# Attention blocks 8 to 13 on 64x64 tiles of TensorE's array, with two output banks

## What was changed

From block 8 on, the scores of a unit are four matmuls in place of two: for each half of the 128 keys and each image a tile of 51 rows x 64 columns. The values are four matmuls in place of two: for each half of the keys and each image a tile of 64 rows x 64 columns; the two halves of the keys are summed in two banks, `turn_ps[:, 0]` and `turn_ps[:, 1]`. Pairs of units give way to single ones: scores of u+2, then values of u. ScalarE copies both banks after the first exponential of the next block, and GpSimd adds the two halves (`sum_halves`). The first values of a block wait for that copy. The sample goes into bank 0 of VectorE's accumulators `acc_ps`, once they have been read, and VectorE takes its maximum at unit 1, ahead of its first sum.

```diff
+QUARTERS_FROM = BLOCKS + 1
+KH = KT // 2
+SAMPLE_EARLY, SHIFT_EARLY = 4, 1
+def in_quarters(a):
+    return a >= QUARTERS_FROM
...
-    return {"sample": 4, "shift": 6, "invert": 9}
+    return {"sample": SAMPLE_EARLY, "shift": SHIFT_EARLY, "invert": 9}
...
-        self.o = sb("o", [128, 2, BP])
+        self.o = sb("o", [128, 2, 2, BP])
...
+    def sample_of(self, Q):
+        a = Q - 1
+        return self.acc_ps[:, 0, :] if in_quarters(a) else self.prep_of(max(a, 0))
...
+                if in_quarters(a):
+                    for k in range(2):
+                        for i in range(2):
+                            rows = slice(STACK * i, STACK * i + KROWS)
+                            mm = pe.matmul(mem.s_ps[KH * k:KH * k + KH, u % 2, i, 0:BP],
+                                           mem.fg[rows, 0, col + KH * k:col + KH * k + KH], g[rows, :],
+                                           start=True, stop=True)
+                    mm.then_inc(s["scores_done"], 1)
+                    return
...
-                    after(pe, s["o_copied"], a - 1)
+                    after(pe, s["o_copied"], a if in_quarters(a) else a - 1)
...
+                if in_quarters(a):
+                    for k in range(2):
+                        keys = slice(KH * k, KH * k + KH)
+                        for i in range(2):
+                            ch = slice(CH * i, CH * i + CH)
+                            mm = pe.matmul(mem.turn_ps[ch, k, 0:BP], mem.h[keys, q, m, ch],
+                                           mem.p[keys, (a * FULL + m) % SLOTS, i, :],
+                                           start=(m == 0), stop=(k == 1 and m == FULL - 1))
+                    mm.then_inc(s["pv_done"], 1)
+                    return
...
-                    pe.wait_ge(s["o_copied"], a)
-                    sample(Q, bank)
+                    if in_quarters(a):
+                        pe.wait_ge(s["dve_sums"], SUMS.joined[a - 1])
+                    else:
+                        pe.wait_ge(s["o_copied"], a)
+                    sample(Q, mem.sample_of(Q))
...
-            for u in range(done, total_units, 2):
+            for u in range(done, QUARTERS_FROM * UNITS, 2):
                 pair(u)
+            made = u + 3
+            for u in range(QUARTERS_FROM * UNITS, total_units):
+                if made < u + 2 < total_units:
+                    scores(u + 2)
+                weighted(u)
+                beside(u)
...
+                if in_quarters(a):
+                    act.activation(mem.o[:, a % 2, :, :], mem.turn_ps[:, :, 0:BP], ACT.Copy, scale=mem.gamma[:, :], **check)\
+                        .then_inc(s["o_copied"], 1)
+                    return
...
-                if a >= 1 and m == 1:
+                if a >= 1 and m == (0 if in_quarters(a) else 1):
                     keep_o(a - 1)
...
-                bank = mem.prep_of(max(B - 1, 0))
+                bank = mem.sample_of(B)
...
+            def sum_halves(a):
+                o = mem.o[:, a % 2, :, :]
+                pool.wait_ge(s["o_copied"], a + 1)
+                pool.tensor_tensor(o[:, 0, :], o[:, 0, :], o[:, 1, :], ALU.add).then_inc(s["o_summed"], 1)
+                pool.wait_ge(s["o_summed"], a - QUARTERS_FROM + 1)
+
             def finish(a):
+                if in_quarters(a):
+                    sum_halves(a)
```

More of the change, by code:

```diff
@@ L261, in den_ps @@
     def den_ps(self):
-        return self.prep_of(LAST)
+        return self.s_ps[:, 0, 0, :]
+    def sample_of(self, Q):
+        a = Q - 1
+        return self.acc_ps[:, 0, :] if in_quarters(a) else self.prep_of(max(a, 0))
 def made_fg(made):
@@ L359, in attention @@
                        "sampled max_read shifted g_turned queries_kept queries_sent features_sent scores_done exp_done pv_done dve_sums pool_sums o_copied den_done "
-                       "den_folded den_summed den_out den_in rden_out rden_in inverted scaled out_made summed checked half_scaled half_made judged counted extra_done extra_kept out_stored_0 out_stored_1")
+                       "den_folded den_summed den_out den_in rden_out rden_in inverted o_summed scaled out_made summed checked half_scaled half_made judged counted extra_done extra_kept out_stored_0 out_stored_1")
         block = ctx.enter_context(nc.Block())
@@ L594, in weighted @@
                 if m == FULL:
-                    pe.matmul(mem.o_of(a)[:, 0:BP], mem.h[:, q, m, :], mem.p_left[:, :], start=False, stop=True)\
+                    to = mem.turn_ps[:, 0, :] if in_quarters(a) else mem.o_of(a)
+                    pe.matmul(to[:, 0:BP], mem.h[:, q, m, :], mem.p_left[:, :], start=False, stop=True)\
                         .then_inc(s["pv_done"], 1)
+                    return
[8 more added lines that the diff above has]
+                    mm.then_inc(s["pv_done"], 1)
                     return
@@ L608, in last_denominators @@
                     pe.wait_ge(s["blocks_set"], 3)
-                pe.wait_ge(s["o_copied"], LAST)
+                pe.wait_ge(s["exp_done"], total_units)
                 pe.matmul(mem.den_ps()[:, 0:BP], mem.block_ones[:, :], mem.p_left[:, :], start=True, stop=False)
@@ L630, in pair @@
                 for v in (u, u + 1):
-                    if v < total_units:
+                    if v < QUARTERS_FROM * UNITS:
                         weighted(v)
                 for v in (u, u + 1):
-                    if v < total_units:
+                    if v < QUARTERS_FROM * UNITS:
                         beside(v)
@@ L745, in keep_o @@
                         act.wait_ge(s["gamma_loaded"], 16)
-                act.activation(mem.o[:, a % 2, :], mem.o_of(a)[:, 0:BP], ACT.Copy, scale=mem.gamma[:, :], **check)\
+                if in_quarters(a):
+                    act.activation(mem.o[:, a % 2, :, :], mem.turn_ps[:, :, 0:BP], ACT.Copy, scale=mem.gamma[:, :], **check)\
+                        .then_inc(s["o_copied"], 1)
+                    return
+                act.activation(mem.o[:, a % 2, 0, :], mem.o_of(a)[:, 0:BP], ACT.Copy, scale=mem.gamma[:, :], **check)\
                     .then_inc(s["o_copied"], 1)
@@ L1059, in finish_last @@
                 dve.wait_ge(s["inverted"], ALL + 1)
-                dve.wait_ge(s["o_copied"], ALL)
+                dve.wait_ge(s["o_summed"], ALL - QUARTERS_FROM)
                 dve.wait_ge(s["out_made"], LAST)
-                dve.tensor_tensor(mem.scaled[:, cols], mem.o[:, LAST % 2, cols], mem.rden[:, cols], ALU.mult)\
+                dve.tensor_tensor(mem.scaled[:, cols], mem.o[:, LAST % 2, 0, cols], mem.rden[:, cols], ALU.mult)\
                     .then_inc(s["half_scaled"], 1)
@@ L1166, in finish @@
                 after(pool, s["out_made"], a)
-                pool.tensor_tensor(mem.scaled[:, :], mem.o[:, a % 2, :], mem.rden[:, :], ALU.mult)\
+                pool.tensor_tensor(mem.scaled[:, :], mem.o[:, a % 2, 0, :], mem.rden[:, :], ALU.mult)\
                     .then_inc(s["scaled"], 1)
@@ L1204, in _ @@
                 finish(a - 1)
+            sum_halves(LAST)
             cols = slice(0, HALF)
             pool.wait_ge(s["inverted"], ALL)
-            pool.wait_ge(s["o_copied"], ALL)
             pool.wait_ge(s["out_made"], LAST)
-            pool.tensor_tensor(mem.scaled[:, cols], mem.o[:, LAST % 2, cols], mem.rden[:, cols], ALU.mult)\
+            pool.tensor_tensor(mem.scaled[:, cols], mem.o[:, LAST % 2, 0, cols], mem.rden[:, cols], ALU.mult)\
                 .then_inc(s["scaled"], 1)
```

## The computation

```python
x = conv_general_dilated(x, k * mask, padding='SAME', feature_group_count=64) + x   # (32, 56, 56, 64)
f = einsum('bnc,cd->bnd', xf, kernel_f)      # 8 features per position
g = einsum('bnc,cd->bnd', xf, kernel_g)      # 8
h = einsum('bnc,cd->bnd', xf, kernel_h)      # 64
s = einsum('bnd,bmd->bnm', g, f)
beta = softmax(s, axis=-1)
o = einsum('bnm,bmc->bnc', beta, h)
return gamma * o + x
```

## Baseline

| what | value |
|---|---|
| time, median of 3 runs | 467.83 us (466.45 to 469.76) |
| profiled execution, span of the slowest core | 465.2 us (the 8 cores: 460.0 to 465.2) |
| PE busy (matmul) | 439.7 us, 95% |
| DVE busy | 382.3 us, 82% |
| ACT busy | 338.4 us, 73% |
| POOL busy | 324.5 us, 70% |
| chain that ended last | PE 68%, DVE 16%, issue 6%, ACT 4% |

### Profiler output for the unedited kernel

How to read it: one execution, slowest core, us unless ns; L and a number is a source line. 1 busy time by engine, 2 the same in 40 slices (tenths; PEclk the granted TensorE clock), 3 DMA queues, 4 the chain that set the end, 5 groups by cost and what they waited for, 6 DMA issues and landing times.

```text
span 465.2 us, 7258 instructions; the slowest of 8 cores (460.0 to 465.2 us)
## 1 busy us (share of the span) xinstructions
PE 439.7 (95%) x2380; PEld 147.4 (32%) x2380; DVE 382.3 (82%) x503; ACT 338.4 (73%) x453; POOL 324.5 (70%) x253
## 2 busy tenths in 40 slices
PE   7897989999999999999999999999999999999990
PEld 3434342323323333332332332232322232232230
DVE  6757868999998899988999889878788787977673
ACT  5567757777777777777777778777887778777861
POOL 4766999898994979949798152674656657566751
PEclk9989989999999999999999999999999999999996
DMA  7300000011030110201103020011211001110100
GB/s 197 118 1 2 1 0 1 4 40 34 4 70 5 29 44 3 60 16 31 41 5 70 6 49 24 7 27 25 31 25 30 22 3 32 24 31 22 23 20 26
DMA packets 35404, 13.98 MB, mean 30 GB/s; under 512 B 30624, under 2 KB 35104, under 8 KB 35232
## 3 DMA queue, kind: packets, MB, share of 16 engines
q1 hardware_dynamic: 35360, 13.46, 12.8%
HBM read 6.92 MB, written 3.54 MB: 22 GB/s over the span
## 4 chain that ended last, share of the span: by engine, by line
PE 68%; DVE 16%; issue 6%; ACT 4%; POOL 3%; DMA 1%; DVEq 0%; SPq 0%; ACTq 0%; POOLq 0%
PE turn_ps L600 44%; PE s_ps L574 14%; DVE acc_ps L1026 8%; ACT p L734 3%; PE turn_ps L595 2%; PE acc_ps L485 2%; POOL y L1145 2%; PE turn_ps L485 1%; DVE acc_ps L993 1%; DVE stack L902 1%; PE turn_ps L504 1%; POOL tap_out L1140 1%; DVE y L889 1%; DMA x<-in_x 1%; PE turn_ps L541 1%
## 5 line engine op out<-in xcount | busy, mean ns | idle before, releaser
L734 ACT ACTIVATE p<-s_ps 128x896 f32<-128x896 f32 x336 | 292.2, 916 | 82.2 <-PE s_ps L574 81.1
L600 PE MATMUL turn_ps<-p,h 128*64 128x448 f32 x1344 | 293.7, 554 | 0.0
L1026 DVE TENSOR_TENSOR acc_ps<-acc_ps,p 128x896 f32<-128x896 f32 x202 | 221.9, 1098 | 40.2 <-ACT p L734 27.8
L1160 POOL TENSOR_TENSOR acc_pool<-acc_pool,p 128x896 f32<-128x896 f32 x57 | 119.4, 2095 | 43.8 <-ACT p L734 42.8
L600 PEld LDWEIGHTS turn_ps<-p,h 128*64 128x64 f32 x1344 | 80.2, 136 | 128.9 <-issue 126.9
L574 PE MATMUL s_ps<-fg 51*128 51x448 bf16 x672 | 99.3, 355 | 4.5 <-ACT p L734 3.7
L1145 POOL TENSOR_TENSOR y<-y,tap_out 128x448 f32<-128x448 f32 x70 | 85.1, 1216 | 13.5 <-ACT tap_out L756 7.2
L1160 POOL TENSOR_TENSOR acc_pool<-p 128x896 f32<-128x896 f32 x13 | 30.4, 2342 | 57.9 <-ACT p L734 57.9
L574 PEld LDWEIGHTS s_ps<-fg 51*128 51x128 bf16 x672 | 24.9, 93 | 118.3 <-ACT p L734 80.9
L1140 POOL TENSOR_SCALAR tap_out<-x,taps 128x448 f32<-128x448 f32 x60 | 46.6, 776 | 0.0
L963 DVE TRANSPOSE_TENSOR_REDUCE den_part<-total 128x28 f32<-128x896 f32 x13 | 23.9, 1835 | 0.4
(11 more groups left out here) (99 smaller groups left out, 235.4 us busy)
## 6 DMA issues: line engine op xcount, KB each, us to landing
rden<-rden_hop SPq DMA_DIRECT2D x26, 112.0 KB, 3.5
out<-out_block SPq DMA_DIRECT2D x13, 224.0 KB, 2.2
x<-in_x SPq DMA_DIRECT2D x1, 1682.0 KB, 11.6
x<-in_x SPq DMA_DIRECT2D x6, 232.0 KB, 5.7
fg<-stack SPq DMA_TRANSPOSE x52, 2.4
den_terms<-left_hop SPq DMA_DIRECT2D x26, 3.5 KB, 2.3
x<-in_x SPq DMA_DIRECT2D x1, 290.0 KB, 3.0
out<-out_block SPq DMA_DIRECT2D x2, 112.0 KB, 1.7
```

The source lines that it names most:

```text
L600: mm = pe.matmul(mem.o_of(a)[ch, 0:BP], mem.h[:, q, m, ch], mem.p[:, (a * FULL + m) % SLOTS, i, :], start=(m == 0), stop=False)
L734: act.activation(mem.p[:, n % SLOTS, :, :], mem.s_ps[:, u % 2, :, 0:BP], ACT.Exp)\
L1026: dve.tensor_tensor(to, before, tile, ALU.add).then_inc(s["dve_sums"], 1)
L1160: pool.tensor_tensor(mem.acc_pool[:, :, :], before, tile, ALU.add).then_inc(s["pool_sums"], 1)
```

## A guess before measuring

TensorE was taken to bound blocks 8 to 13, ScalarE close behind. Saving 2.9 us per block less 0.9 and 0.2 gave 1.8, 10.8 in six, less 0.8: 467.8 less 10 is 457.8, stated as 456.5 us, range 449 to 465.

## Timing with the edit

New time over old: 0.9721, so faster.

| | before | after |
|---|---|---|
| time, median of 4 runs | 468.79 us (466.45 to 472.08) | 456.77 us (453.68 to 458.26) |
| ratio to before | | 0.9721, 95% interval 0.968 to 0.976 |
| profiled span, slowest core | 465.2 us | 456.0 us |
| PE busy | 439.7 us | 425.1 us |
| DVE busy | 382.3 us | 380.0 us |

What follows compares the result with a forecast made beforehand.

Steps and rivals of the forecast that it cites:

- a pair needs 1.89 us of passes: TensorE, blocks 8 to 13: four value passes take 1.49 us and two score passes 0.40 us per pair of units.
- 0.25 us goes at the changes of shape and in the wait for the second exponential: TensorE, each 2.14 us pair: 0.25 us beyond the passes goes at two wide-narrow tile changes and the scores' exponential wait.
- quarters take no fewer passes: TensorE, changed blocks: the same products run in four array quarters at once, with no fewer passes expected.
- loads and products overlap as in halves: TensorE, per unit: overlap assumed; otherwise eight loads and products make a unit 1.2 us, total 487 us; slower chance 0.14.
- a unit takes 0.93 to 0.97 us: TensorE time per unit after the change, against 0.87 us for its exponential on ScalarE.
- 0.12 us is saved per unit and 2.9 us per block of 24: Changed blocks: main saving from dropping the tile shape change, about 0.12 us per unit, 2.9 us per block of 24.
- scores can go unit by unit, so that ScalarE no longer sits idle 0.41 us per pair: Unit order in changed blocks: no reason left for pairs, scores alternate with values, ending ScalarE's 0.41 us idle per pair.
- the double copy costs 0.9 us per block: Block start: first values wait for ScalarE's copy, 0.63 us becoming about 0.95 us; charged 0.9 us per block with wakes.
- VectorE's late start costs 0.2 us per block: VectorE, each changed block: its adds start only after the sample, charged 0.2 us.
- The 24.8 us that VectorE was to fit in: VectorE, busy 22.50 us of 27 before, must fit in a block of some 24.8 us.
- the end takes 0.8 us more: Kernel end: the longer copy and GpSimd's add give back about 0.8 us.
- a fuller saving per unit: Units of changed blocks: the saving may be fuller, so the forecast went from 457.8 to 456.5 us.

## Review

### Why the prediction was right

The main cause is the change between tile shapes on TensorE: one shape for scores and values saves 0.12 us per unit, 2.95 us per block. Before, scores ran on tiles of 51x128 and values on tiles of 128x64, and a pair of units took 2.14 us, of which the passes fill 1.89. With scores and values both on 64x64 tiles (quarters of the array) a unit takes 0.947 us, 1.89 us for two. With only the order changed to unit by unit, on the old tiles, there are two changes of shape per unit in place of two per pair, and a unit took 1.198 us: 0.25 us more than 0.947, the same 0.25 us that a pair lost before. That kernel took 485.1 us, ratio 1.0325. With quarters for the scores alone (488.9 us) or for the values alone (491.6 us) a unit still took 1.21 us, since the shapes still differed in their rows or in their columns. All these kernels alternate between bfloat16 scores and float32 values, so the change of type is not what costs.

The Trainium skill, page "TensorEngine Tiling (Array Packing)", section Key Properties, says that a change of tiling mode, not just of tile, drains the engine. The traces agree: 0.25 us is lost for one change each way, and nothing where the shapes are equal. What they show of it is the loads: with one shape the scores' weights are loaded 0.38 us ahead of their matmuls, under the last pass of values; with two, load and matmul begin together. That the late loads make up the whole 0.25 us is not shown.

Equal shapes gain nothing by themselves, though: on quarters with pairs of units kept the kernel took 469.8 us, ratio 1.000. The 0.972 of the whole change needs both, the shapes for the units and the single order for the boundary of a block, which is what a block takes beyond its 24 full units.

Step by step:

- That a pair needs 1.89 us of passes, and that 0.25 us goes at the changes of shape and in the wait for the second exponential: right in size. The runs put all of it on the change of shape, since the order without that wait lost it twice as often.
- That quarters take no fewer passes, and that loads and products overlap as in halves: right. Eight loads per unit were busy 0.34 us and hidden.
- That a unit takes 0.93 to 0.97 us: it took 0.947. That 0.12 us is saved per unit and 2.9 us per block of 24: (1.07 - 0.947) x 24 = 2.95 us.
- That scores can go unit by unit, so that ScalarE no longer sits idle 0.41 us per pair: right, but the order is worth more than that, and at another place. Quarters with pairs kept took 1.95 us a pair and yet gained nothing, because in pairs the boundary of a block grew: at the start of one block 1.68 us for an exponential behind the copy, at the start of the next 1.19 us for the copy, and once 1.11 us for queries sent late. With the sample two units earlier that kernel took 466.1 us, ratio 0.992. The prediction had no term for this; it did not need one, as the change goes unit by unit.
- That the double copy costs 0.9 us per block: near. A block was 27.76 us, 12 pairs and a boundary of 2.08; it is 25.79 us, 24 units and a boundary of 3.06; so 0.98 us more. The copy took 1.01 us, not 0.95, and TensorE waited 0.88 us. With half of it left out the wait fell to 0.50 us and the block by 0.38 us. But 0.98 is a balance of more than the copy: with only the order changed the boundary was 1.57 us, so the single order took 0.51 off, and values in quarters with their double copy put 0.97 on (2.54 us). Scores in quarters too added the last 0.52, for which the changes to the 128x128 tiles of the last unit and of the sample are a candidate; no run took that apart. That the balance came out near 0.9 is in part luck.
- That VectorE's late start costs 0.2 us per block: it measured nothing. (The 24.8 us that VectorE was to fit in left out what the prediction itself gave back; the block was 25.79 us.) VectorE waited 2.64 us for the sample but caught up within the block, and TensorE never waited for it; with half of the copy left out the block followed the copy to the hundredth.
- That the end takes 0.8 us more: it measured nothing. From the last values to the start of the last operation the kernel before took 7.34 us (451.56 to 458.90) and the changed one 7.33 (443.37 to 450.70). GpSimd's add, 1.13 us from 445.60, ends at 446.73, before the first half of VectorE's reciprocals does.

The sum: from the copy of block 7's output to that of block 13's, 165.57 us before (287.05 to 452.62) and 153.56 after (290.87 to 444.43), 12.0 us less; the other cores differ from these by 0.4 us at most. The terms gave 10. The two terms that measured nothing, 0.2 us in each of six blocks and 0.8 us at the end, are 2.0 us together, which closes the gap. The forecast of 456.5 us instead took 1.3 us more off for a fuller saving per unit, which did not come (2.95 us per block against 2.9), and it started from 467.8 us where the kernel before has a median of 468.8 with its fourth execution. So the mechanism and the main term were right, and that the forecast lies only 0.3 us from the measured 456.8 is luck.

The two profiled spans differ by 9.2 us and not by 12, because the parts that were not changed differ too: in the profiled execution of the changed kernel the granted clock was 0.91 from 40 to 80 us and 0.96 from 80 to 120, against 0.96 and 1.00 before, and it reached the copy of block 7 3.8 us later.

### What to carry to other kernels

Where two products alternate on TensorE, look in the timeline at whether the second one's weights are loaded before its first matmul. If load and matmul begin together and "issue" is all that stands before them, try a common tile shape for both: here it won 0.25 us per change each way although it doubled the count of matmuls, and one of the two reshaped alone won nothing. A longer unit order such as pairs halves that loss, but in this kernel it put more work ahead of each wait at a block's boundary, so once shapes agree, try the shortest order. When an accumulator loses its second buffer, charge the copy together with the waits around it, and look whether work at the tail is hidden before charging it.

### What the runs showed of the hardware that was not expected

- VectorE's small operation on the sample (128x8, float32 to bfloat16) took 0.19 us between GpSimd's additions, and longer inside one. Before, it began at 294.81, lasted 0.92 us and ended at 295.73, and GpSimd's add, 2.09 us from 293.60, ended at 295.69; in the four blocks after that it lasted 1.04 to 1.72 us and again ended 0.04 us behind an add. In the kernel with quarters in pairs it lasted 1.06 us from 351.39 (to 352.45), beside an add of 2.09 us from 350.32 (to 352.41). In the changed kernel it fell into a gap between GpSimd's adds in every block, 0.19 us each time. That the one waits for the end of the other is inferred from these times; no run tested it.
- With quarters in pairs of units, pairs of 1.89 and 2.02 us took turns for most of a block; ScalarE waited 0.16 and 0.30 us for scores in turn. What sets this rhythm was not tried.
